# Stacked operands of an attention stage sent through device memory, with a rotated issue order and the mask product first

### Which function is being tuned?

```python
h = jnp.maximum(_layernorm(x, axis=-1), 0.0)
x = x + _L2_gnn_ref(h, adj, ...)
...
q = split_heads(h @ Wq.T + bq)
k = split_heads(h @ Wk.T + bk)
v = split_heads(h @ Wv.T + bv)
scores = jnp.einsum('bhqd,bhkd->bhqk', q, k) * scale
scores = jnp.where(mask, -jnp.inf, scores)
attn = jax.nn.softmax(scores, axis=-1)
out = jnp.einsum('bhqk,bhkd->bhqd', attn, v)
```

### Which lines change?

The three parts that a group needs are first written to a tensor in device memory, `parted` (three transfers of 256 KB for q and three for k per group: `c_part`). From there one transfer for q and one for k fills the 96 rows of both heads of a pair (384 KB each: `c_stack`). Per graph these are 12 + 8 transfers, where there were 48. The maximum's rows take two transfers per pair instead of four. Each far tile's mask product (a bf16 product with the identity) opens the accumulation, the stacked rows' product closes it, and only the latter stands behind the wait for the maximum's rows. Chain b's last step of a row block is no longer put off by one block. `RUNS` has a new interleaving for every engine. A new table, `AHEAD`, turns each engine's list of a chain so that its first n steps are issued at the end of the turn before, for the next graph: on DVE the first 4 steps of chain a (statistics, shift and the two low parts), on ACT its first 3, on POOL its first. One more, nearly empty turn stands ahead of the first.

```diff
@@ -83,10 +83,7 @@
     for j in range(NI):
         s += [("dve", "score", (j,)), ("pool", "mask", (j,)), ("act", "prob", (j,))]
     for i in range(NI):
-        s += [("pe", "pv", (i,)), ("dve", "recip", (i,)), ("act", "elu_exp", (i,))]
-        if i:
-            s += [("dve", "elu", (i - 1,))]
-    s += [("dve", "elu", (NI - 1,))]
+        s += [("pe", "pv", (i,)), ("dve", "recip", (i,)), ("act", "elu_exp", (i,)), ("dve", "elu", (i,))]
     for c in range(2):
         s += [("pe", "turn", (c,)), ("act", "turned", (c,))]
     s += [("pool", "add_b2", ())]
@@ -117,11 +114,11 @@
     def qk(g):
         out = []
         for t in range(2):
-            out += [("pe", "qk", (g, t)), ("act", "qk_hi", (g, t)), ("dve", "qk_lo", (g, t))]
+            out += [("pe", "qk", (g, t)), ("act", "qk_hi", (g, t)), ("dve", "qk_lo", (g, t)), ("sp", "part", (g, t))]
         return out
 
-    def stack(h):
-        return [("sp", "stack", (h, 0)), ("sp", "stack", (h, 1))]
+    def stack(p):
+        return [("sp", "stack", (p, 0)), ("sp", "stack", (p, 1))]
 
     def far(p, n):
         h, k = 2 * p + n % 2, n // 2
@@ -138,7 +135,7 @@
         return out
 
     PAIRS = NG * G // 2
-    s += qk(0) + stack(0) + stack(1) + stack(2) + stack(3)
+    s += qk(0) + stack(0) + stack(1)
     for p in range(2):
         s += [("pe", "v", (p,)), ("act", "v_copy", (p,))]
     for p in range(PAIRS + 1):
@@ -154,7 +151,7 @@
         if p:
             s += [("pe", "far_pv", (p - 1, NI - 1)), ("act", "far_out", (p - 1,))]
             if p + 1 < PAIRS:
-                s += stack(2 * p + 2) + stack(2 * p + 3)
+                s += stack(p + 1)
         if p and p % (G // 2) == 0:
             g = p // (G // 2) - 1
             s += [("pe", "sum_turn", (g,)), ("dve", "far_recip", (g,)), ("pe", "recip_rows", (g,)), ("dve", "far_norm", (g,))]
@@ -173,34 +170,45 @@
 
 
 
+AHEAD = {
+    "pe": {"a": 0, "b": 0, "c": 2},
+    "dve": {"a": 4, "b": 7, "c": 6},
+    "act": {"a": 3, "b": 0, "c": 5},
+    "pool": {"a": 1, "b": 5, "c": 2},
+    "sp": {"a": 1, "b": 0, "c": 12},
+}
+
+
 RUNS = {
-    "sp": [0, 0, 9, 1, 0, 11, 0, 1, 1],
-    "pe": [0, 1, 0, 2, 1, 2, 3, 0, 2, 1, 0, 2, 1, 0, 2, 1, 0, 1, 1, 0, 1, 1, 0, 2, 2, 0, 2, 4, 1, 1, 0, 1, 1,
...
+    "pe": [0, 1, 2, 2, 1, 1, 6, 0, 1, 0, 1, 2, 0, 1, 2, 2, 0, 4, 3, 0, 1, 1, 0, 1, 2, 0, 1, 0, 1, 3, 1, 0, 2,
...
+    "sp": [0, 1, 15, 1, 0, 2],
 }
 
 
 def engine_order(chains, engine):
-    left = {c: [(c,) + step for step in steps if step[0] == engine] for c, steps in chains.items()}
+    left = {c: [] for c in chains}
+    for c, steps in chains.items():
+        own, n = [step for step in steps if step[0] == engine], AHEAD[engine][c]
+        left[c] = [(c, 0) + step for step in own[n:]] + [(c, 1) + step for step in own[:n]]
     order = []
     for n, count in enumerate(RUNS[engine]):
         c = "abc"[n % 3]
         order += left[c][:count]
         left[c] = left[c][count:]
-    return order + left["c"] + left["b"] + left["a"]
+    return order + sorted(left["c"] + left["b"] + left["a"], key=lambda step: step[1])
 
 
 def gnn_stack_kernel(nc, x, adj, adj_t, w_heads, a_heads, w_out, a_out, w1, b1, w2, b2, gamma, beta,
@@ -303,6 +311,9 @@
         s_id, s_apart, s_slot = sem("identity_ready"), sem("wait_kept_apart"), sem("slot_wait_kept_apart")
 
 
+        parted = nc.dram_tensor("parted", [NG, 2, G, 3, DH, N], F32, kind="Internal").ap()
+
+
         PER = dict(
             a_loaded=16, a_stats=NI, a_aggr=NI, a_var=1, a_rstd=1, a_shift=1, a_norm=NI, a_hi=2, a_lo=2, a_wh=NH * NI,
             a_rowmax=NH * NI, a_small=6, a_brow=NH, a_score=NH * NI, a_mask=NH * NI, a_prob=NH * NI, a_recip=NH * NI,
@@ -314,21 +325,21 @@
             l_wh=2, l_rowmax=NI, l_small=6, l_brow=1, l_score=NI, l_mask=NI, l_prob=NI, l_wh_added=1, l_recip=NI, l_sum=NI,
             c_stats=2 * NI, c_aggr=2 * NI, c_var=2, c_rstd=2, c_shift=2, c_norm=2 * NI, c_bo=1, c_hi=4, c_lo=4,
             c_qk_hi=2 * NG, c_qk_lo=2 * NG, c_v=2, c_near_max=HEADS2 * NI, c_max_hi=PAIRS, c_max_lo=PAIRS,
-            c_max_row=64 * PAIRS, c_far_prob=HEADS2 * NI, c_far_out=PAIRS, c_frecip=2 * NG, c_recip_wide=NG,
+            c_max_row=32 * PAIRS, c_q_parted=48 * NG, c_k_parted=48 * NG, c_far_prob=HEADS2 * NI, c_far_out=PAIRS, c_frecip=2 * NG, c_recip_wide=NG,
             c_ctx=NG, c_o=2, c_mj_sum=2, c_mj_hi=2, c_mj_lo=2, c_mi=NI, c_out=2, c_stored=16)
         S = {n: sem(n) for n in PER}
         full_sem = {c: [sem(f"{c}_bank{i}_full") for i in range(n)] for c, n in BANKS.items()}
-        s_stack = [sem(f"c_stack_slot{i}_filled") for i in range(QRING)]
-        STACKED = 6 * 16
+        s_stack = [sem(f"c_stack_slots{i}_filled") for i in range(QRING // 2)]
+        STACKED = 2 * 16
 
         def after(name, b, n):
 
             v = b * PER[name] + n
             return (s_init, 1) if isinstance(v, int) and v <= 0 else (S[name], v)
 
-        def stacked(b, h):
-
-            return s_stack[h % QRING], b * (HEADS2 // QRING * STACKED) + (h // QRING + 1) * STACKED
+        def stacked(b, p):
+
+            return s_stack[p % 2], b * (PAIRS // 2 * STACKED) + (p // 2 + 1) * STACKED
 
 
         def a_bank_of(step, args):
@@ -425,19 +436,20 @@
         block = ctx.enter_context(nc.Block())
 
 
-        FIRST, LAST = LAG["c"] + 1, B - 1
+        EARLY = max(ahead["a"] for ahead in AHEAD.values()) > 0
+        FIRST, LAST = LAG["c"] + 1, B - 1 - EARLY
 
         def turns(engine, steps, name):
             order = engine_order(CHAINS, name)
 
             def run(turn):
-                for chain, e, step, args in order:
-                    graph = turn - LAG[chain]
-                    ahead = graph + 1 if step.startswith("next_") else graph
-                    if not isinstance(turn, int) or 0 <= graph and ahead < B:
-                        steps[chain + "_" + step](ahead, *args)
-
-            for t in range(FIRST):
+                for chain, ahead, e, step, args in order:
+                    graph = turn - LAG[chain] + ahead
+                    loaded = graph + 1 if step.startswith("next_") else graph
+                    if not isinstance(turn, int) or 0 <= graph and loaded < B:
+                        steps[chain + "_" + step](loaded, *args)
+
+            for t in range(-1 if EARLY else 0, FIRST):
                 run(t)
             with engine.Fori(FIRST, LAST) as t:
                 run(t)
@@ -493,31 +505,35 @@
                 sp.wait_ge(*after("b_ffn", b, 2))
                 sp.dma_start(b_tile[:, :, :], x_v[b]).then_inc(S["b_reloaded"], 16)
 
-            def c_stack(b, h, t):
-                g, at = h // G, slice(DH * (h % G), DH * (h % G) + DH)
-                if h >= QRING and t == 0:
-                    sp.wait_ge(*after("c_far_prob", b, far_tile(h - QRING, NI - 1) + 1))
+            def c_part(b, g, t):
+
+                sp.wait_ge(*after("c_qk_lo", b, 2 * g + t + 1))
+                for r, part in enumerate(((0, 0, 1), (2, 3, 2))[t]):
+                    sp.dma_start(parted[g, t, :, r, :, :], qk_part[:, part, :].bitcast(F32))\
+                        .then_inc(S[("c_q_parted", "c_k_parted")[t]], 16)
+
+            def c_stack(b, p, t):
+                if t == 0 and p >= 2:
+                    sp.wait_ge(*after("c_far_prob", b, far_tile(2 * p - 3, NI - 1) + 1))
                     sp.sem_inc(s_slot, 1)
-                ring, parts = ((qs, (0, 0, 1)), (ks, (2, 3, 2)))[t]
-                sp.wait_ge(*after("c_qk_lo", b, 2 * g + t + 1))
-                for r, part in enumerate(parts):
-                    sp.dma_start(ring[r * DH:(r + 1) * DH, h % QRING, :].bitcast(F32),
-                                 qk_part[at, part, :].bitcast(F32)).then_inc(s_stack[h % QRING], 16)
+                g, h = p // 2, 2 * (p % 2)
+                sp.wait_ge(*after(("c_q_parted", "c_k_parted")[t], b, 48 * (g + 1)))
+                sp.dma_start((qs, ks)[t][0:3 * DH, h:h + 2, :].bitcast(F32),
+                             parted[g, t, h:h + 2].rearrange("h r d n -> (r d) h n")).then_inc(s_stack[p % 2], 16)
 
             def c_max_rows(b, p):
                 for r, name in ((0, "c_max_hi"), (1, "c_max_lo")):
                     sp.wait_ge(*after(name, b, p + 1))
-                    for k in (0, 1):
-                        sp.dma_start(qs[3 * DH + r:3 * DH + r + 1, (2 * p + k) % QRING, :]
-                                     .rearrange("p (i n) -> p i n", i=NI).bitcast(F32),
-                                     negm[k * NI:(k + 1) * NI, r, :].bitcast(F32)).then_inc(S["c_max_row"], 16)
+                    at = 2 * (p % 2)
+                    sp.dma_start(qs[3 * DH + r:3 * DH + r + 1, at:at + 2, :].rearrange("p k (i n) -> p (k i) n", i=NI)
+                                 .bitcast(F32), negm[:, r, :].bitcast(F32)).then_inc(S["c_max_row"], 16)
 
             def c_store(b):
                 sp.wait_ge(*after("c_out", b, 2))
                 sp.dma_start(out_v[b], y_x[:, :, :]).then_inc(S["c_stored"], 16)
 
             sp.wait_ge(s_init, 1)
```

(37 more changed lines are left out.)

### What does the profiler show before the change?

How to read it: one execution, slowest core, us unless ns; L and a number is a source line. 1 busy time by engine, 2 the same in 40 slices (tenths; PEclk the granted TensorE clock), 3 DMA queues, 4 the chain that set the end, 5 groups by cost and what they waited for, 6 DMA issues and landing times.

```text
span 3274.0 us, 48101 instructions
## 1 busy us (share of the span) xinstructions
PE 2679.2 (82%) x15179; PEld 2000.2 (61%) x15300; DVE 1875.1 (57%) x5359; ACT 1365.2 (42%) x2633; POOL 690.7 (21%) x554
## 2 busy tenths in 40 slices
PE   1577898989889798879989888978979898897757
PEld 1465667675666667566766657666766757674433
DVE  4445656565666666566666656666565656564332
ACT  1233454534444453544445453444445344442322
POOL 0213122221212221221212222121222223120110
PEclk9889999999999898999989998999989999997867
DMA  3000101111010101101010110101010110101010
GB/s 117 1 7 7 37 17 34 26 28 27 14 41 20 37 17 34 27 13 41 14 37 17 34 27 23 31 15 37 17 41 19 34 27 8 39 14 30 18 35 17
DMA packets 73391, 88.31 MB, mean 27 GB/s; under 512 B 15616, under 2 KB 47360, under 8 KB 73088
## 3 DMA queue, kind: packets, MB, share of 16 engines
q1 hardware_dynamic: 73088, 84.60, 9.7%
HBM read 25.30 MB, written 8.39 MB: 10 GB/s over the span
## 4 chain that ended last, share of the span: by engine, by line
issue 49%; PE 24%; POOL 13%; DVE 7%; ACT 3%; SPq 1%; DMA 1%; POOLq 0%; DVEq 0%; another core or an unknown queue 0%; ACTq 0%
PE a_bank L815 8%; POOL xp L552 5%; PE c_bank L420 3%; PE a_bank L420 2%; PE c_bank L1030 2%; POOL bp L578 1%; POOL bp L557 1%; POOL o_x L573 1%; POOL y_x L589 1%; PE c_bank L951 1%; POOL b_norm_t L545 1%; PE c_bank L1008 1%; POOL o_x L563 1%; SPq L504 1%; ACT b_tile L681 1%
## 5 line engine op out<-in xcount | busy, mean ns | idle before, releaser
L815 PE MATMUL a_bank<-whx,xp 128*128 128x259 f32 x2048 | 537.5, 409 | 61.9 <-DVE wh L1230 28.1
L1325 DVE CUSTOM_DVE_ANT_0 c_bank<-mask_n,c_bank 128x512 f32<-128x512 bf16 x512 | 352.1, 698 | 409.5 <-PE c_bank L951 406.8
L552 POOL TENSOR_TENSOR xp<-xp,mask_t 128x512 f32<-128x512 f32 x256 | 293.2, 1162 | 1320.9 <-DVE xp L1207 1320.9
L815 PEld LDWEIGHTS a_bank<-whx,xp 128*128 128x128 f32 x2048 | 401.8, 203 | 153.8 <-DVE wh L1230 32.9
L734 ACT ACTIVATE yp<-c_bank 128x512 f32<-128x512 f32 x512 | 298.1, 594 | 399.8 <-PE c_bank L967 204.6
L951 PE MATMUL c_bank<-ks,qs 96*128 96x512 f32 x512 | 267.6, 541 | 117.8 <-DMA ks<-qk_part 103.1
L420 PE MATMUL a_bank<-wo_hi,a_fr 128*128 128x258 f32 x1024 | 253.2, 327 | 47.7 <-DVE a_fr L1168 42.1
L965 PE MATMUL c_bank<-qs,ks 98*128 98x512 f32 x512 | 254.4, 508 | 30.2 <-DMA qs<-negm 11.9
L981 PE MATMUL c_bank<-yp,ones 128*32 128x512 f32 x1024 | 260.8, 607 | 4.7 <-issue 4.7
L982 PE MATMUL c_bank<-yp,y_v 128*32 128x512 f32 x1024 | 260.9, 607 | 0.0
L951 PEld LDWEIGHTS c_bank<-ks,qs 96*128 96x128 f32 x512 | 101.1, 206 | 236.4 <-DMA ks<-qk_part 84.7
(11 more groups left out here) (215 smaller groups left out, 5441.9 us busy)
## 6 DMA issues: line engine op xcount, KB each, us to landing
qs<-qk_part SPq DMA_DIRECT2D x384, 64.0 KB, 2.0
ks<-qk_part SPq DMA_DIRECT2D x384, 64.0 KB, 2.0
x_in<-in_x_dram SPq DMA_DIRECT2D x16, 512.0 KB, 3.8
b_tile<-in_x_dram SPq DMA_DIRECT2D x16, 512.0 KB, 3.8
out_dram<-y_x SPq DMA_DIRECT2D x16, 512.0 KB, 2.9
qs<-negm SPq DMA_DIRECT2D x256, 2.0 KB
whx<-in_w_heads_dram SPq DMA_DIRECT2D x2, 512.0 KB, 4.3
yp<-in_adj_dram SPq DMA_DIRECT2D x1, 1024.0 KB, 8.3
```

Source lines behind the costliest of these rows:

```text
L552: pool.tensor_tensor(xp[:, n % XRING, :], xp[:, n % XRING, :], mask_t[:, j, :], ALU.add)\
L815: last = pe.matmul(bank_at("a", "pv", h, i)[:, 0:D + 3], t, whx[:, j, h, 0:D + 3], start=(j == 0), stop=(j == NI - 1))
L1325: dve.tensor_tensor_reduce(tile[:, :], mask_n[:, i, :], tile[:, :], 1.0, LOWEST, ALU.add, ALU.max, max_t[:, (h // 2) % 2, (h % 2) * NI + i ...
```

### How long did it take before?

| | before |
|---|---|
| time, median of 3 runs | 3280.61 us (3278.89 to 3280.94) |
| the profiled execution: its time / its span | 3275.81 us / 3274.0 us |
| PE busy (TensorE) | 2679.2 us, 82% |
| DVE / ACT / POOL busy | 1875.1 / 1365.2 / 690.7 us |
| PE busy between 1000 and 1400 us, and between 1400 and 1800 us | 348.27 and 346.69 us of 400 |
| PE busy between 3100 and 3274 us (chain c nearly alone) | 114.84 us of 174 |
| mean granted TensorE clock, between 1000 and 1400 us, and from 3100 us | 0.94, 0.74 of full speed |

### What was expected?

PE was taken to bound the kernel, busy 347 of 400 us in full turns. About 6 us a turn gained over 15 turns, less 10 us at the end: 3281 - 90 + 10 = about 3200 us, range 3110 to 3290 us.

### Did it help?

The edit cost 3.9% of the run time.

The changed kernel takes 3406.33 us (median of 4 runs, 3404.42 to 3411.27), the kernel before 3279.75 us in the same comparison: ratio 1.0388, 95% interval 1.037 to 1.0406. It is slower by 127 us, where 3200 us were forecast.

What follows compares the result with a forecast made beforehand.

Steps and rivals of the forecast that it cites:

- The step that failed: Stacked rows' path through device memory: 9 to 10 us, half hidden by chain a's work; gain 2.8 us a turn.
- the round trip: From the last low part through device memory to the first near tile: about 9 to 10 us.
- the old wait of 5.6 us a turn: PE's near tiles waiting for the stacked rows, 36.4 us in 1200 us; half counted as gained.
- a gain of 6: Each full turn: 5.5 + 2.8 - 2 = about 6 us gained, over 15 turns 90 us.
- The wait of TensorE for the normalised input: Chain a's transposes waiting for normalised x_in, about 6.5 us a turn; most of it should go through the rotation.
- the term for the rotation: Next graph's statistics, shift and normalisation at the end of the turn before: gain 5.5 us a turn.
- losses elsewhere: The new order elsewhere may lose some: 2 us a turn taken off.
- The order of mask product and stacked product: In the far tiles: the order of mask and stacked product moves no work; no gain counted.
- the counter-case named in the prediction: First near tile waits the whole round trip (5 us more), new waits eat the rotation's gain: about 3340 us; slower 0.17.
- The ends: Last turns, chain c nearly alone: about 5 us each for the round trip, 10 us.

### Why was the prediction wrong?

The forecast was 3200 us (3110 to 3290), with "faster" at 0.78; measured were 3406.3 us, 3.9% slower than before.

**The main cause: the writes to device memory, 4 x 32 x 512 each, keep only as much as four of the sixteen transfer engines busy, and the read of k then leaves 14 us later than it need, in every turn.** The changed kernel writes 256 KB in a pattern of 4 x 32 x 512, as the three parts of a head lie between one head and the next. During the writes the engines' mean share is 0.26 at 101 GB/s, and the read of k leaves 20.7 us after the first write. With the tensor laid out so that the write is a plain 128 x 512, the writes go at 253 GB/s with a share of 0.68, the read of k leaves after 6.4 us, and the kernel takes 3105.3 us. With that layout and one unused row between the heads, which makes the write 4 x 32 x 512 again and changes nothing else, it takes 3389.9 us. So the shape of the write costs 285 us, more than twice the 127 us that the change lost. The Trainium skill, "DMA: Bandwidth & Descriptors", section "Why a DMA increments its semaphore by 16 and not by 1", says that the number of engines is the largest one up to 16 that divides the slowest dimension, not of size 1, of both access patterns; by that rule 4 x 32 x 512 gives 4 and 128 x 512 gives 16. The shares here agree with it, though they are means and no run shows the engines one by one.

**The step that failed.** The prediction put the round trip at 9 to 10 us from the last low part to the first near tile, and counted half of the old wait of 5.6 us a turn as gained. It took its speed from loads and stores of 512 KB that land in 3.8 and 2.9 us, whose patterns begin with 128, and did not look at the shape of the new writes, though the diff shows it. Measured: the last low part of k starts at 1313.26 us, the first near tile at 1336.59 us, 23 us; the last write alone takes 14.15 us to land; the wait rose from 5.7 to 11.7 us a turn instead of falling. At full width the term would have been right: the read of k leaves 5.0 us after the last low part starts and its parts land 3.0 us after their issue, an estimate of some 9 us for the whole way, and the wait is 2.5 us a turn, a gain of 3.2 where 2.8 were counted.

This one term is as large as the miss in the full turns. Over the 13 turns from the first to the 14th store of the output, a turn takes 187.2 us before and 197.0 us after, a loss of 9.8 us where a gain of 6 was forecast. With writes of 128 x 512 it takes 179.3 us, with the unused row 195.9 us: 16.6 us for the shape of the write.

**The waits were paid a second time, in clock.** The prediction had no term for this. Behind the wait of 8.5 us in front of ScalarE's copy and again behind the one for the stacked rows, TensorE is granted a clock of 0.50 of full speed (1.2 GHz) for at least 3 us, and a pair of products of 128 x 258 takes 0.63 us instead of 0.40. Of the 281 us between the profiled spans with and without the unused row, 240 us are idle time of TensorE and 41 us busy time for the same instructions.

**The rotation took one wait away and brought others.** The wait of TensorE for the normalised input, 42.3 us in 1200, is gone, as forecast. But the loop's jump back now stands behind the rotated steps, where the next projection's copy is needed: ScalarE stands still for 6.0 and 3.9 us, and TensorE waits 8.3 us a turn for it, against 6.6 us for the input before. TensorE's own stand-still behind its jump grew too, from 6.1 to 16.5 us in 1200. With the loop written out and the lists unchanged, the stand-stills of both are gone and the kernel takes 3359.0 us. The jump is thus worth 47 us, less than the 86 us of the waits for the copy in the whole kernel, because TensorE then waits for the same writes at the next place (121.4 us in 1200 instead of 71.2). Its idle time stays the same (720.1 and 714.6 us); 41 of the 47 us are busy time. In the turns looked at, one wait of 10.8 us with one slow stretch behind it has taken the place of two waits (8.5 and 3.3 us) with one each. The Trainium skill, "Runtime: NRT & Kernel Launch", section "Instruction fetch mechanics", says that a taken branch to code outside the engine's present window has to fetch it by DMA first; the unrolled run agrees with it.

The stand-still also depends on the writes: ScalarE's first one is 5.9 us on average with the narrow writes (35.4 us in 6), 2.2 us with writes of 128 x 512 (15.2 us in 7), 2.0 us without writes (11.7 us in 6). So part of the jump's cost is the writes' too. That the code's transfers queue on the same engines as the writes would explain it, but no run shows on which engines they go.

Even without the writes the term for the rotation, 5.5 us a turn less 2 us for losses elsewhere, does not come out: with the stacking from tile to tile and all else as changed, the kernel takes 3241.9 us, but its full turns take 186.9 us on average against 187.2. The waits for the projection's copy (12.4 us in 1200), for the maximum of a near tile (19.3, before 1.9), TensorE's own stand-stills (19.6, before 6.1) and the stacked rows (51.8, before 36.4) have taken the place of the wait for the input. No run has the rotation alone, so what it is worth by itself stays open.

**What the pieces are worth.** The upper left cell is the kernel before; the others have the mask product first and fewer transfers for the maximum's rows as well.

| | stacked from tile to tile | writes of 4 x 32 x 512 | writes of 128 x 512 |
|---|---|---|---|
| old order | 3279.8 us | 3654.5 us | not run |
| new order | 3241.9 us | 3406.3 us | 3105.3 us |

The old order with the slow path is the worst: TensorE waits nearly 32 us a turn there for the stacked rows. The narrow path costs 375 us in the old order and 164 us in the new one, so the new order hides 210 us of it, and gains 38 us without it. Against stacking from tile to tile the path at full width is worth 137 us (3241.9 - 3105.3).

**What was right.** TensorE's work did not change (2679.2 and 2682.9 us busy), and the loss is waiting. The order of mask product and stacked product has no clear weight: with the mask product second the kernel takes 3414.7 us, 8 us more, with intervals that overlap. And the counter-case named in the prediction had the right cause, a near tile that waits for the round trip in every turn; it allowed 5 us more for it, the trace shows 6.0. But it summed to 4 us a turn where 9.8 were lost, its chance was put at 0.17, and neither the new wait at the jump nor the clock was in any term.

**The ends.** 10 us more were expected for the last two turns together, as chain c is nearly alone there and pays for the round trip. They became shorter: from the 14th store to the last it takes 336.9 us before (2933.77 to 3270.62 us) and 329.9 us after (3069.75 to 3399.65 us). Only the very last turn is longer, 163.9 us against 161.5. With the writes of 128 x 512 the two take 287.1 us, 50 us less than before, so a good part of the 175 us which that kernel gains lies outside the full turns, where the prediction looked for no gain.

### What carries over to other kernels?

Before a path through device memory is judged, read the outermost size of each transfer's pattern on both sides: here one stride that does not merge (4 x 32 x 512 for 128 x 512) made every write narrow and turned a gain of 5.3% into a loss of 3.3%. A DMA share that stood at about a quarter (0.26) while transfers were waited for was the sign of it. When steps are rotated over a loop's end, look at what each engine needs first behind the jump. And judge an order by its full turns, not by the wait that it removes: one wait went, and others took its place.

### What had not been expected of the hardware

- A write of 256 KB as 4 x 32 x 512 holds the DMA share at 0.26 and moves 101 GB/s, as 128 x 512 it reaches 0.68 and 253 GB/s. The issuing queue is held too: six writes take 9.26 us of it against 3.63 us.
- A load that meets the narrow writes (512 KB, issued close behind them) lands in 10.0 us instead of 3.8; with writes of 128 x 512 it needs 4.0.
- The stand-still of an engine behind a loop's jump is no fixed cost: 2.0 us on ScalarE without the writes, 5.9 us beside the narrow writes, where a second one of 3.9 us follows after a single instruction.
- Two waits cost TensorE more than one of about their length: each has its own stretch at a clock of 0.50 behind it, and with the loop written out 41 us of busy time go while the idle time stays.
